# The dynamic-time-warping stage in skewed blocks of 19 columns on 128 partitions

### Which function is being tuned?

```python
def _dtw_cost(D):
    row0 = jnp.cumsum(D[0])
    def row_step(prev_row, d_row):
        first = d_row[0] + prev_row[0]
        def col_step(left, inp):
            d_ij, up, diag = inp
            r = d_ij + jnp.minimum(jnp.minimum(up, left), diag)
            return (r, r)
        _, rest = lax.scan(col_step, first, (d_row[1:], prev_row[1:], prev_row[:-1]))
        row = jnp.concatenate([first[None], rest])
        return (row, row)
    _, rows = lax.scan(row_step, row0, D[1:])
    return jnp.concatenate([row0[None], rows], axis=0)
...
        # _backtrack, from (T1-1, T2-1) to (0, 0):
        choice = jnp.argmin(jnp.stack([cd, cu, cl]))
        ni = jnp.where(choice <= 1, i - 1, i)
        nj = jnp.where((choice == 0) | (choice == 2), j - 1, j)
...
        D = _pairwise_euclidean(small, large)
        R = _dtw_cost(D)
        i_idx, j_idx, valid = _backtrack(R, T_small, T_large)
        contrib = small[i_idx] * valid[:, None].astype(small.dtype)
        expanded = jnp.zeros((T_large, d), dtype=small.dtype).at[j_idx].add(contrib)
```

### Which lines change?

The forward pass no longer holds one batch element per partition but eight lanes for each, seven of which compute blocks of 19 columns (14 in the last), on 128 partitions in all. A block runs four rows behind the block to its left, so there are 152 steps on 19 columns in place of 128 rows of 128. Every four steps a shuffle hands the last column of four rows to the next lane, and the scan takes its initial value from that column. The distances are stored in this skewed layout with margins that the second layer zeroes at its beginning, and the finished rows leave for DRAM block by block, in 21 transfers in place of 4. In the second block the entry column is found by a running maximum over column numbers counted through all batch elements, in place of a multiply-and-add scan, and one of the comparisons is moved behind it.

```diff
+class Wave:
+    LANES, BLOCKS, ROWS, COLUMNS = 8, 7, 4, 19
+    T = S + ROWS * (BLOCKS - 1)
+    LANE = T * COLUMNS
+    LAST = S - COLUMNS * (BLOCKS - 1)
...
+    def store_rows(cls, engine, dist, b, d, stored):
+        full = cls.BLOCKS - 1
+        skewed = (cls.T + cls.ROWS) * cls.COLUMNS
+        first = b * (cls.LANES * cls.LANE)
+        engine.dma_start(dist[bass.ds(first, full * skewed)].rearrange("(k t j) -> t k j", k=full, j=cls.COLUMNS)[0:S],
+                         d[:, 0:full * cls.COLUMNS].rearrange("p (k j) -> p k j", k=full)).then_inc(stored, 16)
+        engine.dma_start(dist[bass.ds(first + full * skewed, S * cls.COLUMNS)].rearrange("(t j) -> t j", j=cls.COLUMNS)[:, 0:cls.LAST],
+                         d[:, full * cls.COLUMNS:S]).then_inc(stored, 16)
...
+    CLEARED = 16 * (2 * (BLOCKS - 1))
+    @classmethod
+    def clear_margins(cls, engine, dist, zeros, cleared):
+        lanes = dist.rearrange("(b k n) -> b k n", k=cls.LANES, n=cls.LANE)
+        for k in range(cls.BLOCKS - 1):
+            before, behind = cls.ROWS * k, cls.T - S - cls.ROWS * k
+            for first, rows in ((0, before), (before + S, behind)):
+                if rows:
+                    engine.dma_start(lanes[:, k, first * cls.COLUMNS:(first + rows) * cls.COLUMNS],
+                                     zeros[:, 0:rows * cls.COLUMNS]).then_inc(cleared, 16)
+        engine.dma_start(lanes[:, cls.BLOCKS - 1:cls.LANES, :].rearrange("b k n -> b (k n)"), zeros).then_inc(cleared, 16)
...
-        sp.dma_start(self.dist[n], self.d[v][:, :]).then_inc(self.d_stored[v], 16)
+        Wave.store_rows(sp, self.dist, n, self.d[v], self.d_stored[v])
...
+                Wave.clear_margins(sp, dist, k.ins["c_zeros"], distances.margins_cleared)
+                sp.wait_ge(distances.margins_cleared, after(Wave.CLEARED))
...
-        LOADS = ((0, 8), (8, 40), (40, S))
-        COSTS = ((0, 64), (64, 104), (104, 120), (120, S))
+        T, COLUMNS, ROWS = Wave.T, Wave.COLUMNS, Wave.ROWS
+        LOADS = ((0, 8), (8, 40), (40, T))
+        COSTS = ((0, 64), (64, 112), (112, S))
...
-            dd = sbf("dd", [B, S, S])
-            rr = sbf("rr", [B, S, W])
-            low = [sbf(f"low{j}", [B, S]) for j in range(2)]
-            zeros = sbf("zeros", [B, S])
-            big = sbf("big", [B, W])
+            dd = sbf("dd", [128, T, COLUMNS])
+            rr = sbf("rr", [128, T + 1, COLUMNS + 1])
+            low = [sbf(f"low{j}", [128, COLUMNS]) for j in range(2)]
+            start = sbf("start", [128, 1])
...
-                    for (r0, r1), landed in zip(LOADS, dist_in):
-                        sp.dma_start(dd[:, r0:r1, :], dist[:, r0:r1, :]).then_inc(landed, 16)
-                    sp.dma_start(iota_j[:, :], k.ins["c_iota"]).then_inc(iota_in, 16)
-                    sp.wait_ge(big_set, after(2))
-                    sp.dma_start(costs[:, 0, :], big[:, :]).then_inc(edge_out, 16)
-                    sp.wait_ge(edge_out, after(16))
-                    for (r0, r1), written in zip(COSTS, costs_out):
-                        sp.wait_ge(row_ready, after(r1))
-                        sp.dma_start(costs[:, r0 + 1:r1 + 1, :], rr[:, r0:r1, :]).then_inc(written, 16)
-                        sp.wait_ge(written, after(16))
-                        sp.dma_start(cost[r0:r1, :, :], costs[:, r0 + 1:r1 + 1, :].rearrange("b i j -> i b j")).then_inc(tables_in, 16)
-                        sp.dma_start(above[r0:r1, :, :], costs[:, r0:r1, :].rearrange("b i j -> i b j")).then_inc(tables_in, 16)
+                    for (t0, t1), landed in zip(LOADS, dist_in):
+                        sp.dma_start(dd[:, t0:t1, :].rearrange("p t n -> p (t n)"),
+                                     Wave.lanes(dist)[:, t0 * COLUMNS:t1 * COLUMNS]).then_inc(landed, 16)
+                        if t0 == 0:
+                            sp.dma_start(start[:, :], k.ins["c_wave"]).then_inc(start_in, 16)
+                    sp.dma_start(iota_all[:, :], k.ins["c_iota_all"]).then_inc(iota_in, 16)
+                    sp.dma_start(lane_iota[:, :], k.ins["c_iota_all"][0].rearrange("(b j) -> b j", j=S)).then_inc(iota_in, 16)
+                    sp.wait_ge(edge_set, after(3))
+                    def write(c, j):
+                        (r0, r1), t0 = COSTS[c], COSTS[c][0] + ROWS * j
+                        first, width = j * COLUMNS, Wave.width(j)
+                        sp.wait_ge(row_ready, after(t0 + r1 - r0))
+                        sp.dma_start(costs[:, r0:r1, first:first + width],
+                                     rr[j::Wave.LANES, t0 + 1:t0 + r1 - r0 + 1, 1:width + 1]).then_inc(costs_out[c], 16)
+                    def read(c):
+                        r0, r1 = COSTS[c]
+                        sp.wait_ge(costs_out[c], after(16 * Wave.BLOCKS))
+                        sp.dma_start(cost[r0:r1, :, 1:W], costs[:, r0:r1, :].rearrange("b i j -> i b j")).then_inc(tables_in, 16)
+                        first = max(r0, 1)
+                        sp.dma_start(above[first:r1, :, 1:W],
+                                     costs[:, first - 1:r1 - 1, :].rearrange("b i j -> i b j")).then_inc(tables_in, 16)
+                    for j in range(Wave.BLOCKS):
+                        write(0, j)
+                    read(0)
+                    for j in range(4):
+                        write(1, j)
+                    for j in range(3):
+                        write(1, j + 4)
+                        write(2, j)
+                    write(2, 3)
+                    read(1)
+                    for j in range(4, Wave.BLOCKS):
+                        write(2, j)
+                    read(2)
                     sp.wait_ge(tables_in, after(32 * len(COSTS)))
                 @block.gpsimd
                 def _(pool):
                     k.prime(pool)
-                    pool.memset(big[:, :], BIG).then_inc(big_set, 1)
-                    pool.memset(rr[:, :, 0:1], BIG).then_inc(big_set, 1)
-                    pool.memset(zeros[:, :], 0.0).then_inc(zero_set, 1)
+                    pool.memset(rr[:, 0:ROWS + 1, :], BIG).then_inc(big_set, 1)
                     pool.memset(entry[:, :], 0.0).then_inc(zero_set, 1)
+                    pool.memset(cost[:, :, 0:1], BIG).then_inc(edge_set, 1)
+                    pool.memset(above[:, :, 0:1], BIG).then_inc(edge_set, 1)
+                    pool.memset(above[0:1, :, 1:W], BIG).then_inc(edge_set, 1)
                     projection.constants(pool)
                     projection.biases(pool)
...
-                    dve.wait_ge(dist_in[0], after(16))
-                    dve.wait_ge(big_set, after(2))
-                    dve.wait_ge(zero_set, after(2))
-                    dve.tensor_tensor_scan(rr[:, 0, 1:W], dd[:, 0, :], zeros[:, :], 0.0, ALU.add, ALU.add).then_inc(row_ready, 1)
-                    def row(i, j):
-                        dve.wait_ge(row_ready, after(i))
-                        dve.tensor_tensor(low[j][:, :], rr[:, i - 1, 1:W],
-                                          rr[:, i - 1, 0:S], ALU.min).then_inc(row_min, 1)
-                        dve.wait_ge(row_min, after(i))
-                        dve.tensor_tensor_scan(rr[:, i, 1:W], low[j][:, :],
-                                               dd[:, i, :], BIG, ALU.min, ALU.add).then_inc(row_ready, 1)
-                    for (r0, r1), landed in zip(LOADS, dist_in):
+                    dve.wait_ge(big_set, after(1))
+                    dve.wait_ge(zero_set, after(1))
+                    dve.wait_ge(start_in, after(16))
+                    FROM = [lane - 1 if lane % Wave.LANES else lane + Wave.LANES - 1 for lane in range(32)]
+                    FROM[Wave.LANES - 1::Wave.LANES] = range(Wave.LANES - 1, 32, Wave.LANES)
+                    def row(t):
+                        dve.wait_ge(row_ready, after(t))
+                        dve.tensor_tensor(low[t % 2][:, :], rr[:, t, 1:COLUMNS + 1], rr[:, t, 0:COLUMNS], ALU.min).then_inc(row_min, 1)
+                        dve.wait_ge(row_min, after(t + 1))
+                        before = start[:, :] if t == 0 else rr[:, t + 1, 0:1]
+                        dve.tensor_tensor_scan(rr[:, t + 1, 1:COLUMNS + 1], low[t % 2][:, :], dd[:, t, :], before,
+                                               ALU.min, ALU.add).then_inc(row_ready, 1)
+                    def hand_on(t):
+                        dve.wait_ge(row_ready, after(t + ROWS))
+                        dve.stream_shuffle(rr[:, t + ROWS + 1:t + 2 * ROWS + 1, 0], rr[:, t + 1:t + ROWS + 1, COLUMNS], FROM).then_inc(handed_on, 1)
+                    for (t0, t1), landed in zip(LOADS, dist_in):
                         dve.wait_ge(landed, after(16))
-                        for i in range(max(r0, 1), r1):
-                            row(i, i % 2)
+                        for first in range(t0, t1, ROWS):
+                            dve.wait_ge(handed_on, after(first // ROWS))
+                            for t in range(first, first + ROWS):
```

(71 more changed lines are left out.)

### What did one profiled run look like?

The page is one execution under the profiler, slowest core; times in us unless marked ns, Lnnn a source line. Parts: engine busy times, 40 slices in busy tenths (PEclk is TensorE's granted clock), DMA queues, the critical chain, the costliest instruction groups (busy, mean ns, idle before and its releaser), DMA issues. The chain is left out here.

```text
span 1745.1 us, 31953 instructions
## 1 busy us (share of the span) xinstructions
PE 1392.1 (80%) x9741; PEld 1170.7 (67%) x9741; DVE 1199.7 (69%) x2997; ACT 640.9 (37%) x1786; POOL 367.5 (21%) x525
## 2 busy tenths in 40 slices
PE   5659999999999994716335678878699899799998
PEld 2338888888888884705212466666586788688887
DVE  7957778778777875995969377777453565355554
ACT  3422333332323231312101366666232767323322
POOL 6840000000000000000025243443233111122221
PEclk8869999999999997867655699999799999899999
DMA  6642112211311122555263487897122122100000
GB/s 204 216 129 62 39 40 58 56 38 38 74 39 38 48 63 42 179 101 130 72 180 97 124 174 183 183 191 170 46 73 85 56 85 89 39 19 18 18 18 18
DMA packets 192369, 154.11 MB, mean 88 GB/s; under 512 B 18550, under 2 KB 182215, under 8 KB 189992
## 3 DMA queue, kind: packets, MB, share of 16 engines
q1 hardware_dynamic: 160756, 122.10, 28.5%
q10 hardware_dynamic: 31540, 31.13, 5.9%
HBM read 106.37 MB, written 45.76 MB: 87 GB/s over the span
## 5 line engine op out<-in xcount | busy, mean ns | idle before, releaser
L875 DVE TENSOR_TENSOR moa_oe<-moa_mask,moa_ogT 128x1024 fp32r<-128x1024 bf16 x128 | 155.4, 1225 | 36.1 <-PE moa_k_ps L93 33.3
L91 PE MATMUL moa_k_ps<-moa_w_out_hi,moa_oe 128*128 128x256 f32 x512 | 150.4, 294 | 13.1 <-DVE moa_oe L875 13.1
L92 PE MATMUL moa_k_ps<-moa_w_out_lo,moa_oe 128*128 128x256 f32 x512 | 144.1, 281 | 0.0
L93 PE MATMUL moa_k_ps<-moa_w_out_hi,moa_oe 128*128 128x256 f32 x512 | 143.8, 281 | 0.0
L2033 PE MATMUL L_b_ps<-L_v,L_pT 128*128 128x128 f32 x1024 | 129.6, 285 | 1.2 <-issue 1.2
L2033 PEld LDWEIGHTS L_b_ps<-L_v,L_pT 128*128 128x128 f32 x1024 | 123.3, 199 | 6.8 <-issue 6.6
L1690 POOL TENSOR_TENSOR L_att<-L_masked,L_mask_add 128x512 f32<-128x512 f32 x64 | 81.4, 1271 | 151.1 <-DVE L_masked L1762 151.1
L91 PEld LDWEIGHTS moa_k_ps<-moa_w_out_hi,moa_oe 128*128 128x128 f32 x512 | 97.1, 190 | 21.8 <-issue 16.3
L2023 PE MATMUL L_r_ps<-ident,L_prob 128*128 128x128 f32 x512 | 77.9, 284 | 34.2 <-DVE L_pT L1746 27.9
L1090 PE MATMUL proj_kv_ps<-proj_cT,L_wk 128*128 128x128 f32 x256 | 38.1, 297 | 82.2 <-PEq L1169 50.4
L91 PE MATMUL moa_y_ps<-moa_w_value_hi,moa_xnT_hi 128*128 128x512 f32 x256 | 103.3, 404 | 0.0
(11 more groups left out here) (343 smaller groups left out, 3800.1 us busy)
## 6 DMA issues: line engine op xcount, KB each, us to landing
bounce<-L_rel SPq DMA_DIRECT2D x64, 258.0 KB, 5.3
moa_mask<-chosen SPq DMA_DIRECT2D x32, 512.0 KB, 6.2
L_shifted<-bounce SPq DMA_DIRECT2D x64, 256.0 KB, 4.2
L_values<-proj_v ACTq DMA_DIRECT2D x32, 136.0 KB, 2.1
L_v<-L_values SPq DMA_DIRECT2D x32, 136.0 KB, 2.9
ret_cT<-in_ctxT_pairs_dram SPq DMA_DIRECT2D x16, 256.0 KB, 2.9
ret_staged_values<-in_w_value_dram ACTq DMA_DIRECT2D x8, 512.0 KB, 4.2
ret_staged_outputs<-in_w_out_dram ACTq DMA_DIRECT2D x8, 512.0 KB, 4.0
```

Of the source, the lines that this page charges most:

```text
L91: pe.matmul(out, x_hi, w_hi, start=first, stop=False)
L92: pe.matmul(out, x_hi, w_lo, start=False, stop=False)
L93: return pe.matmul(out, x_lo, w_hi, start=False, stop=last)
L875: dve.tensor_tensor(oe[e % 2][:, :, :, :].rearrange("p a m s -> p a (m s)"), mask[:, e, :, :].rearrange("p m s -> p (m s)").unsqueeze(1).t ...
```

### How long did it take before?

| | |
|---|---|
| Time, median of 3 (lowest to highest) | 1751.95 us (1747.43 to 1753.27) |
| Profiled execution: its own time, its span | 1746.86 us, 1745.1 us |
| Mean granted TensorE clock | 0.897 |
| Busy: TensorE, VectorE, ScalarE, GpSimd | 80%, 69%, 37%, 21% |
| 690 to 790 us (forward block): TensorE, VectorE busy | 37.87, 88.02 us of 100; DMA share 0.61 |
| 790 to 930 us: TensorE, VectorE busy | 61.06, 102.49 us of 140; DMA share 0.46 |

### Faster or slower?

About level: a run takes 0.44% less time than it did.

| | before | after |
|---|---|---|
| Median of 19 executions (lowest to highest) | 1748.46 us (1745.23 to 1753.96) | 1740.51 us (1735.53 to 1747.8) |
| Ratio, 95% interval | | 0.9956 (0.9944 to 0.9967) |
| Profiled execution, its span | 1745.1 us | 1737.4 us |

The account below looks back on a forecast made before the run. VectorE's dependent forward-pass chain was taken as the bound. Terms -22 (forward pass), -2.3 (pass removed), +7 (tail), +3 (second layer) sum to -14 us: 1738 us, likely 1725 to 1750; faster by over 0.3% 0.80.

Parts of the forecast that it names:

- That the steps set the pace and their gain reaches the end: Forward pass: VectorE's dependent minima and scans, 96.8 us, alone set the pace; shortening them should shorten the program by as much.
- The forward pass at 75 us: Forward pass: 152 steps of 428 ns, 65 us, plus shuffles 7 and start value 3, make 75 us; 22 us gained.
- the scan's start value: Forward pass: 3 us allowed because each scan's start value is now read from a tile.
- The minimum, foretold at 173 ns: Forward-pass step: the minimum, 279 ns at 128 columns and 156 at 2, should take 173 ns.
- The shuffles at 0.2 us: Forward pass: 37 shuffles at an estimated 0.2 us, about a short operation's time, add 7 us.
- The tail 7 us longer: Behind the last row: the wait, 6.5 us before, should grow by about 7 us as rows leave in 76-byte pieces.
- The strongest way to a slower kernel: Table writes: pieces costing twice 41 ns need 73 us from step 64 on; time about 1774 us; slower given 0.08.
- The later start of the stage, 3 us: Second layer: storing distances in 76-byte pieces and zeroing the margins may delay it by 3 us.
- the shorter second block, 2.3: Second block: one pass of 2.3 us leaves the chain before the steps are sent.

### Why the prediction came out right, and which terms were off

**The main cause of the outcome.** The kernel is 7.7 us faster because the forward pass, a chain of dependent VectorE steps before whose end no later layer can start, fell from 97.2 to 84.9 us. Another 2.3 us came from the one pass over the table that left the chain of the second block. Of these 14.7 us, 3.6 went to a longer wait for the table behind the last row, 2.5 to a later start of the stage (of which 1.0 is no more than executions of one kernel differ by), and 0.4 to the transfer of the entry columns. Per step the account of the forward pass is short: before, 127 steps of 279 + 412 + 71 ns; after, 152 steps of 179 + 257 + 70 ns, and 37 shuffles. A block with 15% of the columns has steps of 66% of the time, and there are more of them.

**That the steps set the pace and their gain reaches the end: right.** The forward pass lost 12.4 us, and with the other terms the stage ended 8.1 us earlier; the span fell by 7.7.

**The forward pass at 75 us: the term that was mis-sized.** It took 84.9. The prediction had taken 184 ns for the scan from a line through 128 and 2048 columns, and had allowed 3 us, 20 ns a step, for the scan's start value, the left neighbour's column, which is read from a tile. The start value costs 60 ns. With a constant in its place, the 19-column scan fell from 257 to 198 ns, and the forward pass to 75.9 us. In the kernel before, the same operand raised the 128-column scan from 412 to 473 ns. Over 151 scans that is 9 us where 3 were allowed. The other 14 ns, from 184 to 198, stay without that operand. The line had been drawn from a scan on 16 partitions to one on 128. A tensor-tensor operation on 128 by 128 elements took 292 ns in the kernel before and one on 16 by 128 took 279, a difference of about the same size; that this explains the 14 ns was not tried in a run of its own. The minimum, foretold at 173 ns, took 179. The Trainium skill, VectorE: DVE Perf Modes, section The TRN2 errata, says that operations with SBUF sources pay a fixed cost for each instruction, and gives (N + 151) / 0.96 ns for an fp32 tensor-tensor add, found exact there at 512 and 2048 columns. By that formula 19 columns would be an estimated 177 ns; the trace, with 179 for this minimum on 128 partitions, agrees. For 128 columns it would be an estimated 291 ns, which the 292 on 128 partitions meet and the 279 on 16 partitions do not.

**The shuffles at 0.2 us: right.** A shuffle hands the last column of four rows to the next lane. The chain of one such step in the kernel after, from the timeline:

```profile
719.93 0.26 DVE L1297 TENSOR_TENSOR_SCAN warpf_rr<-warpf_low,warpf_rr,warpf_dd 128x19 f32<-128x19 f32 x1
720.23 0.01 DVE L1302 LOAD_MASK_SELECT warpf_rr<-warpf_rr  x1
720.23 0.17 DVE L1302 STREAM_SHUFFLE warpf_rr<-warpf_rr 128x4 f32<-128x4 f32 x1
720.43 0.18 DVE L1294 TENSOR_TENSOR warpf_low<-warpf_rr 128x19 f32<-128x19 f32 x1
```

From the shuffle's start to the next minimum's are 0.20 us, 37 times: 7.4 us.

**The tail 7 us longer: it was 3.6.** The mechanism was there, the price was not. The prediction put 41 ns of an engine on each 76-byte piece, and so 37 us of all 16 engines on the pieces and 10 on the readbacks. All transfers of the stage's own queue between 722 and 792 us, pieces and readbacks, took 37.7% of 16 engines, which is 26 us. With the scan started from a constant, so that the steps were faster and the engines full, they took 48.9%, 34 us. When the same bytes left in long pieces, the queue carried 13,904 packets fewer and its share was 23.7%. So a short piece cost 0.140 x 70 x 16 / 13,904 = 11 ns more than the same bytes in a long one, and with the faster steps 20 ns ((0.489 - 0.237) x 70 x 16 / 13,904). Neither figure holds the long pieces' own time, or what the short ones cost the projection's queue, whose 5,936 packets took 33.0 and 34.8% of the engines beside them and 24.1% beside long ones; with that counted in, the differences are an estimated 18 and 29 ns. The strongest way to a slower kernel, pieces at twice 41 ns, was far off by either count. Still the pieces cost the time between the last row and the readback: 2.2 of the 3.6 us went away with long ones. The Trainium skill, DMA: Bandwidth & Descriptors, section Specifications, asks for 512 bytes or more to reach the full rate. The trace agrees in direction: the last write landed 5.1 us after its issue where that of the kernel before, in longer pieces, took 1.9.

**The later start of the stage, 3 us, and the shorter second block, 2.3.** The second block became 2.3 us shorter, as foretold. The later start, for which storing the distances in short pieces and zeroing the margins had been allowed 3 us, measured 2.5. Only 1.5 of it is shown to come from the change, at the end of the second layer, where the last stores land later. For the margins nothing is shown: half of the other 1.0 was there before the zeroing began, and the same point of the second layer came at 179.0 and 180.6 us in two executions without the zeroing and at 180.0 and 179.3 in two with it. So that 2.5 lies near 3 is in part chance.

**Two errors of opposite sign.** 22 us foretold for the forward pass were 12.4, and the 7 us of the tail 3.6. They partly cancel, and the forecast of 14 us became 7.7. That the forecast time, 1738 us, lies 2.5 us from the measured 1740.51 is luck in part: the kernel before took 1748.46 us in these executions, 3.5 less than the 1751.95 that the forecast had started from. Neither limit gave much when it was lifted alone. With the scan started from a constant, 9 us of steps left the forward pass and the tail took back 6.5 of them, growing from 10.2 to 16.7 us, and the kernel was not measurably faster (ratio 0.9959 to the kernel before, against 0.9956). With long pieces alone the ratio was 0.9951. The second block began 2.9 and 2.6 us earlier with these two edits; with both of them it began 10.5 us earlier, the tail was 8.6 us and the ratio 0.9899.

### What carries over to other kernels?

Before splitting a dependent chain into narrower blocks, price one step with every operand that it will have. A short operation is mostly fixed cost: here a tensor-tensor operation took 156 ns on 2 columns and 179 on 19. A start value read from a tile, 60 ns, cost as much as some 29 columns of the scan, which took 412 ns on 128 columns and 4424 on 2048, 2.09 ns a column. Look next at who empties what the steps fill: rows that left in short pieces kept the DMA engines full here, and faster steps then mostly lengthened the wait behind the last one. Where two such limits lie close together, an experiment that lifts one of them may show little in the time until the other is lifted too. And before a difference of 1 us between two traces is put down to an edit, look at how much the same point moves between executions of one kernel.

### What did the runs show of the hardware that was not expected?

- A scan whose start value is read from a tile took some 60 ns longer than one with a constant: 473 against 412 ns on 16 partitions and 128 columns, 257 against 198 on 128 partitions and 19 columns.
- 76-byte writes to DRAM took 11 to 20 ns of an engine more than the same bytes in long pieces, and an estimated 18 to 29 with what another queue's packets lost beside them. They were dear by their number, 14,336, and by the time to their landing.
- The second layer stored its distances in 14,336 short pieces with no delay beyond the last of them: from its first to its sixteenth element it took 504.9 us, against 504.8 in the kernel before.
